# Attention: the maxima's matmuls as an even stream that runs two steps into the next group, their split and store in two portions by GpSimd and ScalarE

### What is the reference?

```python
attn = jnp.einsum('bhqd,bhkd->bhqk', q, k) * SCALE
pos = jnp.arange(N, dtype=jnp.float32)
diff = pos[None, :] - pos[:, None]
diff = jnp.where(diff > 0, 0.0, diff)
alibi = diff[None, :, :] * slopes[:, None, None] * MAX_BIAS
attn = attn + alibi[None]
w = jax.nn.softmax(attn, axis=-1)
out = jnp.einsum('bhqk,bhkd->bhqd', w, v)
```

### Which lines change?

GpSimd splits the maxima in two portions, those of heads 0 to 2 (24 columns) and of head 3 (8 columns), and also writes the diagonal blocks of the bias window; ScalarE copies the two transposes out of PSUM, and each portion has its own buffer, store and semaphore. TensorE issues two maximum matmuls in every step, at first 4 of a group ahead of the steps, so that the last two steps of a group carry the first four of the group after the next. The first portion is transposed at step 25 of the group before, the second at step 0 of the group itself, whose scores wait for its store from step 3 (head 3) on. The last key tile's weighing moves into steps 0 to 3 of the next group, and the copy of the finished sums to step 4.

```diff
-        negp = c.sb("c_negp", [P, 3, 32], BF16)
-        neg_rows = c.sb("c_neg_rows", [96, P], BF16)
+        negp = c.sb("c_negp", [P, 96], BF16)
+        rows_a = c.sb("c_rows_a", [3 * 24, P], BF16)
+        rows_b = c.sb("c_rows_b", [3 * 8, P], BF16)
...
-        LEAD = 30
+        AHEAD = 4
...
+            def store_a(g):
+                sp.wait_ge(s["m_copied"], 2 * g + 1)
                 sp.sem_inc(s["sp_begun"], 1)
                 for i in range(3):
-                    dst = qpack[MAX_ROW + i:MAX_ROW + i + 1, bass.ds(g % RING, 1)].rearrange("r o h (t q) -> r (o h t) q", q=P)
-                    sp.dma_start(dst, neg_rows[32 * i:32 * i + 32, :]).then_inc(s["m_stored"], 16)
-            store_max(0)
+                    dst = qpack[MAX_ROW + i:MAX_ROW + i + 1, bass.ds(g % RING, 1), 0:3].rearrange("r o h (t q) -> r (o h t) q", q=P)
+                    sp.dma_start(dst, rows_a[24 * i:24 * i + 24, :]).then_inc(s["a_stored"], 16)
...
+            store_a(0)
+            store_b(0)
+            store_a(1)
+            store_b(1)
             with sp.Fori(0, GROUPS - RING) as g:
-                store_max(g + 1)
                 sp.wait_ge(s["pv_done"], (g + 1) * QT + 1)
                 sp.sem_inc(s["sp_begun"], 1)
                 load_group(sp, g + RING, g)
-            with sp.Fori(GROUPS - RING, GROUPS - 1) as g:
-                store_max(g + 1)
-            sp.wait_ge(s["m_stored"], 48 * GROUPS + 16)
+                store_a(g + 2)
+                store_b(g + 2)
+            with sp.Fori(GROUPS - RING, GROUPS - 2) as g:
+                store_a(g + 2)
+                store_b(g + 2)
...
+            def center(g, h):
+                at = g % HEAD_GROUPS * HEADS_PER_GROUP + h
+                pool.tensor_scalar(window[:, h, 3 * P:4 * P], tri[:, :], s8[:, at:at + 1], None, ALU.mult).then_inc(s["center_done"], 1)
+            def split(g, part):
+                a, n, done = ((0, 24, s["split_a"]), (24, 8, s["split_b"]))[part]
+                parts = negp[:, 3 * a:3 * (a + n)].rearrange("p (i x) -> p i x", i=3)
+                step = lambda k: g * 4 + (2 * part + k)
+                pool.wait_ge(s["neg_ready"], g * 2 + (part + 1))
+                pool.tensor_copy(parts[:, 0, :], neg[:, a:a + n]).then_inc(s["neg_step"], 1)
+                pool.wait_ge(s["neg_step"], step(1))
+                pool.tensor_tensor(neg[:, a:a + n], neg[:, a:a + n], parts[:, 0, :], ALU.subtract).then_inc(s["neg_step"], 1)
+                pool.wait_ge(s["neg_step"], step(2))
+                pool.tensor_copy(parts[:, 1, :], neg[:, a:a + n]).then_inc(s["neg_done"], 1)
+                pool.wait_ge(s["neg_done"], g * 2 + part + 1)
+                pool.tensor_tensor(parts[:, 2, :], neg[:, a:a + n], parts[:, 1, :], ALU.subtract).then_inc(done, 1)
+            def negatives(g, following):
+                for h in range(2):
+                    if following:
+                        pool.wait_ge(s["maxs_free"], g * 64 + 16 * (h + 1))
+                        center(g + 1, h)
+                split(g, 0)
+                if following:
+                    center(g + 1, 2)
+                split(g, 1)
+                if following:
+                    center(g + 1, 3)
+            def values(g):
                 pool.wait_ge(s["pv_done"], g * QT + 1)
                 pool.tensor_copy(v_cur[:, :, :, 0:HEAD_DIM],
-                                 v_all[:, bass.ds(g, 1)].rearrange("p o k (h x) -> p (o k) h x", x=HEAD_DIM)).then_inc(s["v_ready"], 1)
...
-                pe.matmul(pmax[:, n % 2, :], q, k, start=True, stop=True).then_inc(s["maxs_ready"], 1)
-        def turn_max(pe, g):
-            pe.wait_ge(s["mp2"], g + 1)
-            pe.transpose(pmax[0:96, 0, 0:P // 2].bitcast(BF16), negp[:, :, :].rearrange("p i x -> p (i x)"),
+                                 v_all[:, g].rearrange("p k (h x) -> p k h x", x=HEAD_DIM)).then_inc(s["v_ready"], 1)
...
+            for g in range(GROUPS):
+                negatives(g, g + 1 < GROUPS)
+                values(g)
...
+        def max_tile(pe, g, n, first=False, turned=None):
+            h, qt, half = n // 16, n // 2 % 8, n % 2
+            if not (first and n < 2):
+                pe.wait_ge(s["maxs_free"], g * 64 + (n - 1))
+            if turned is not None:
+                pe.wait_ge(s["m_copied"], turned)
...
+        def turn_max(pe, g, part, free):
+            a, n, done = ((0, 24, s["split_a"]), (24, 8, s["split_b"]))[part]
+            pe.wait_ge(done, g + 1)
+            pe.wait_ge(s["maxs_free"], free)
+            pe.transpose(pmax[0:3 * n, 0, 0:P // 2].bitcast(BF16), negp[:, 3 * a:3 * (a + n)],
                          identb[:, :]).then_inc(s["m_turned"], 1)
-        def second_pass(pe, g, with_next):
+        def second_pass(pe, g, ahead, first=False):
             ring = g % RING
-            pe.wait_ge(s["m_stored"], (g + 1) * 48 + 16)
-            if with_next:
+            pe.wait_ge(s["a_stored"], (g + 1) * 48)
+            if ahead >= 1:
                 pe.wait_ge(s["pack_loaded"], (g + 2) * (16 * LOADS))
             for j in range(32):
                 kt, h = j // 4, j % 4
-                n0, n1 = (64 * j // LEAD, 64 * (j + 1) // LEAD) if with_next and j < LEAD else (0, 0)
-                max_tiles(pe, g + 1, n0, min(n0 + 1, n1), False)
+                if ahead >= 1 and j < 30:
+                    tiles, of = [AHEAD + 2 * j, AHEAD + 2 * j + 1], g + 1
+                elif ahead >= 2:
+                    tiles, of = [2 * (j - 30), 2 * (j - 30) + 1], g + 2
+                    if j == 30:
+                        pe.wait_ge(s["pack_loaded"], (g + 3) * (16 * LOADS))
+                else:
+                    tiles, of = [], None
+                turned = None
+                if j == 0:
+                    turn_max(pe, g, 1, (g + 1) * 64 + (AHEAD - 1) if ahead >= 1 else (g + 1) * 64)
+                    turned = g * 2 + 2
+                if ahead >= 1 and j == 25:
+                    turn_max(pe, g + 1, 0, (g + 1) * 64 + (AHEAD + 2 * j - 1))
+                    turned = g * 2 + 3
+                if tiles and turned is None:
+                    max_tile(pe, of, tiles[0])
+                if j == 3:
+                    pe.wait_ge(s["b_stored"], (g + 1) * 48)
                 pe.wait_ge(s["exp_done"], g * 32 + (j + 1))
...
+                if tiles and turned is not None:
+                    max_tile(pe, of, tiles[0], turned=turned)
+                if tiles:
+                    max_tile(pe, of, tiles[1])
                 if j >= 4:
                     weigh(pe, g, j // 4 - 1, j % 4)
-            if with_next:
-                turn_max(pe, g + 1)
-            for i in range(4):
-                weigh(pe, g, QT - 1, i)
+                elif not first:
+                    weigh(pe, g - 1, QT - 1, j)
...
+                if t == 14:
+                    turn_max(pe, 0, 0, 55)
+                for tile in range(4 * t, 4 * t + 4):
+                    max_tile(pe, 0, tile, first=True, turned=1 if tile == 56 else None)
...
-            turn_max(pe, 0)
+            pe.wait_ge(s["pack_loaded"], 2 * (16 * LOADS))
+            for n in range(AHEAD):
+                max_tile(pe, 1, n)
             pe.wait_ge(s["tri_split"], 4)
-            with pe.Fori(0, GROUPS - 1) as g:
-                second_pass(pe, g, True)
-            second_pass(pe, GROUPS - 1, False)
+            second_pass(pe, 0, 2, first=True)
+            with pe.Fori(1, GROUPS - 2) as g:
+                second_pass(pe, g, 2)
+            second_pass(pe, GROUPS - 2, 1)
+            second_pass(pe, GROUPS - 1, 0)
+            for i in range(4):
+                weigh(pe, GROUPS - 1, QT - 1, i)
...
+            def copy_a(g, first=False):
+                act.wait_ge(s["m_turned"], g * 2 + 1)
+                if not first:
+                    act.wait_ge(s["a_stored"], g * 48)
+                act.activation(rows_a[:, :], pmax[0:72, 0, 0:P // 2].bitcast(BF16), ACT.Copy).then_inc(s["m_copied"], 1)
...
+            def copy_sums(g):
+                act.activation(o_all[:, bass.ds(g, 1), :].rearrange("p o q -> p (o q)"), po[:, :], ACT.Copy).then_inc(s["o_copied"], 1)
+            def exponentials(g, following, first=False):
                 for j in range(32):
                     kt = j // 4
+                    if j == 0:
+                        copy_b(g, first)
+                    if following and j == 25:
+                        copy_a(g + 1)
+                    if j % 4 == 0 and not (first and kt < 2):
+                        act.wait_ge(s["pv_done"], g * QT + kt)
+                        if kt == 1:
+                            copy_sums(g - 1)
                     act.wait_ge(s["scores_ready"], g * 32 + (j + 1))
-                    if j % 4 == 0:
-                        if kt >= 2:
-                            act.wait_ge(s["pv_done"], g * QT + kt)
                     act.activation(probs[:, j % 8, :], pst[:, j % 2, :], ACT.Exp).then_inc(s["exp_done"], 1)
```

(136 more changed lines are left out.)

### What does the profiler show before the change?

The page is one execution under the profiler, slowest core; times in us unless marked ns, Lnnn a source line. Parts: engine busy times, 40 slices in busy tenths (PEclk is TensorE's granted clock), DMA queues, the critical chain, the costliest instruction groups (busy, mean ns, idle before and its releaser), DMA issues.

```text
span 1922.5 us, 23262 instructions
## 1 busy us (share of the span) xinstructions
PE 1317.9 (69%) x7288; PEld 577.6 (30%) x7288; DVE 1390.3 (72%) x1833; ACT 894.1 (47%) x900; POOL 863.9 (45%) x382
## 2 busy tenths in 40 slices
PE   4669999999999599999744373653837437284333
PEld 2233333333335467777211020210202112020101
DVE  7487777777761523233168989989899998989997
ACT  3205555555566222323437274462744637356342
POOL 5500000000000100000078889978899788988975
PEclk9789999999999689999766595855858668586756
DMA  5540110110000000000062522425224251422520
GB/s 176 132 90 1 33 32 15 17 32 1 1 1 1 24 12 19 19 16 14 4 253 97 219 69 99 162 90 219 69 108 154 101 207 69 147 111 93 199 77 11
DMA packets 56561, 153.47 MB, mean 80 GB/s; under 512 B 8805, under 2 KB 16534, under 8 KB 56198
## 3 DMA queue, kind: packets, MB, share of 16 engines
q1 hardware_dynamic: 56506, 152.80, 24.1%
HBM read 127.80 MB, written 24.77 MB: 79 GB/s over the span
## 4 chain that ended last, share of the span: by engine, by line
DVE 12%; PE 11%; issue 9%; POOL 9%; ACT 9%; DMA 2%; SPq 0%; DVEq 0%; POOLq 0%; ACTq 0%
DVE m_decay L1416 7%; PE m_aside L1079 5%; POOL xn L1329 4%; DVE early L1416 3%; ACT m_decay L1275 2%; POOL early L1329 2%; DVE m_prod L1436 2%; POOL m_prod L1339 1%; DMA m_du_rep<-du_scr 1%; PE m_aside L1106 1%; ACT L1275 1%; PE m_aside L1097 1%; PE m_aside L1114 1%; POOL m_soft L1345 1%; PE m_y L1137 1%
## 5 line engine op out<-in xcount | busy, mean ns | idle before, releaser
L1329 POOL TENSOR_TENSOR xn<-m_du_rep,m_b_rep 128x1024 f32<-128x1024 f32 x171 | 415.0, 2440 | 386.7 <-DMA m_du_rep<-du_scr 334.7
L1147 PE MATMUL m_y<-m_prod,m_ysel 128*32 128x512 f32 x1024 | 204.9, 944 | 374.5 <-DVE m_prod L1436 374.5
L1275 ACT ACTIVATE m_decay<-m_delta_rep,m_neg_a 128x1024 f32<-128x1024 f32 x256 | 284.9, 1116 | 354.7 <-DVE m_prod L1436 314.8
L521 ACT ACTIVATE c_probs<-c_pst 128x1024 f32<-128x1024 f32 x256 | 261.8, 1023 | 179.2 <-PE c_pst L443 178.8
L1416 DVE TENSOR_TENSOR_SCAN m_decay<-m_decay,xn 128x1024 f32<-128x1024 f32 x128 | 292.9, 2288 | 23.5 <-ACT m_decay L1275 18.2
L1436 DVE TENSOR_TENSOR m_prod<-m_decay,m_c_rep 128x1024 f32<-128x1024 f32 x192 | 234.8, 1223 | 31.1 <-PE m_y L1147 12.6
L539 DVE CUSTOM_DVE_ANT_0 c_junk<-c_pmax,c_window 128x512 bf16<-128x512 f32 x256 | 176.0, 691 | 96.1 <-PE c_pmax L416 88.1
L416 PE MATMUL c_pmax<-c_kpack,c_qpack 114*128 (+1 forms) x512 | 202.9, 402 | 45.4 <-DVE c_mx L539 16.2
L1329 POOL TENSOR_TENSOR early<-m_du_rep,m_b_rep 128x1024 f32<-128x1024 f32 x85 | 207.1, 2436 | 25.1 <-DVE m_decay L1416 21.2
L403 POOL COPY c_v_cur<-v_all 128x256 f32 x8 | 3.2, 400 | 472.4 <-PE c_po L463 472.4
L1147 PEld LDWEIGHTS m_y<-m_prod,m_ysel 128*32 128x32 f32 x1024 | 35.8, 147 | 537.5 <-DVE m_prod L1436 412.9
(11 more groups left out here) (165 smaller groups left out, 1624.1 us busy)
## 6 DMA issues: line engine op xcount, KB each, us to landing
m_delta_rep<-delta_scr SPq DMA_DIRECT2D x64, 512.0 KB, 7.0
m_du_rep<-du_scr SPq DMA_DIRECT2D x64, 512.0 KB, 7.7
m_b_rep<-bc_scr SPq DMA_DIRECT2D x32, 512.0 KB, 5.7
m_c_rep<-bc_scr SPq DMA_DIRECT2D x32, 512.0 KB, 6.4
delta_scr<-m_delta SPq DMA_DIRECT2D x16, 512.0 KB, 2.6
du_scr<-m_soft SPq DMA_DIRECT2D x16, 512.0 KB, 3.0
c_qpack<-parts_scr SPq DMA_DIRECT2D x72, 64.0 KB
c_kpack<-parts_scr SPq DMA_DIRECT2D x72, 64.0 KB
```

The source lines that it names most:

```text
L521: act.activation(probs[:, j % 8, :], pst[:, j % 2, :], ACT.Exp).then_inc(s["exp_done"], 1)
L1147: mm = pe.matmul(y[D_PER * j:D_PER * (j + 1), cut(n)], ysel[:, :], prod[:, (QUADS * Q + j) % RING_P, cut(n)], start=False, stop=True, skip ...
L1275: act.activation(decay[:, U % 2, :], delta_rep[:, r, :], ACT.Exp, scale=neg_a[:, K // BATCH % 2, p:p + 1]).then_inc(s["exp_done"], 1)
L1329: pool.tensor_tensor(drive[U % 3], du_rep[:, r, :], b_rep[:, sg, :], ALU.mult).then_inc(s["drive_done"], 1)
```

### How fast was the old version?

| | |
|---|---|
| median of 3 runs | 1925.53 us (1917.68 to 1927.05) |
| profiled execution, its own time | 1924.4 us |
| its span on the core | 1922.5 us |
| TensorE matmul busy | 1317.9 us (69%) |
| VectorE busy | 1390.3 us (72%) |
| ScalarE busy | 894.1 us (47%) |
| GpSimd busy | 863.9 us (45%) |
| mean granted TensorE clock | 0.806 of full speed |

### What was predicted before the run?

TensorE was taken to bound the attention stage: 4.6 us saved less 1.3 given back, net 3.3 at each of seven boundaries, 23 us, plus about 3 at the first group, 26 us in all, giving 1899 us, range 1887 to 1914.

### Did it help?

New time over old: 0.9885, so faster.

The changed kernel takes 1898.77 us (median of 7 runs, 1892.62 to 1909.5) against 1927.05 us for the kernel before (7 runs, 1917.68 to 1933.66): ratio 0.9885, 95% interval 0.9860 to 0.9909. Its profiled execution has a span of 1890.7 us at a mean granted clock of 0.813.

What follows compares the result with a forecast made beforehand.

Steps and rivals of the forecast that it cites:

- the gap at the group boundary: At each of seven group boundaries, TensorE's idle time and the half clock behind it should go, saving 4.6 us a boundary.
- The clock term: Behind each group boundary's wait, 3.22 us at granted clock 0.50 instead of 1.00 were said to cost about 1.6 us.
- The idle term: At the group boundary TensorE is idle 2.99 of 5.18 us, mostly 2.63 us waiting for a transfer after the last weighing.
- What was given back: Per boundary about 1.3 us: second transpose 0.26, waits for ScalarE's copy at steps 0 and 25 some 0.3 each, store 0.4.
- moving VectorE's split to GpSimd: Between two boundaries VectorE is busy 39.48 of 49.60 us and has slack, so this is worth nothing there by itself.
- The 3 us at the first group: At the first group of attention, whose store is waited for in the same way, about 3 us more should be saved.
- The rival: GpSimd's operations, transpose and copy come late twice a group, the maxima stop and the clock falls: 1935 us; slower has 0.06.

### Why was the prediction right, and which of its terms were not?

The forecast was 1899 us by 26 us saved in attention, and 1898.77 was measured. The profiled executions confirm the 26 (first exponential to last copy of sums 466.6 us before, 440.3 after). The mechanism was right. That the whole time agrees to 0.2 us is luck, for the seven runs of the changed kernel spread from 1892.62 to 1909.5 us, and the 26 itself came about by errors that cancel among its terms. In what follows, step j runs from the start of a group's exponential j to the start of the next.

**The main cause, forecast rightly: the gap at the group boundary.** Before, TensorE finished a group's scores, transposed the next maxima, did the last weighing and then waited for the stored maxima. With the change the store is done while TensorE works on. With this gap alone put back into the changed kernel a group took 61.09 us instead of 56.63: the gap is worth 4.46 us a group, more than the 3.97 by which the change as a whole shortened it from 60.60. The whole kernel then took 1929.84 us against 1918.68 for the kernel before beside it, no gain at all (ratio 1.0042, 0.9983 to 1.0100). So the other parts of the change together gain nothing while the gap is there.

**The clock term was mis-sized.** The prediction charged 1.6 us a boundary for the 3.22 us at half clock (0.50) that follow the gap, as if TensorE had set the pace all through them. From the first matmul behind the gap to the exponential of step 4 it took 7.69 to 7.97 us where the clock fell and 6.95 to 6.99 where it did not: the dip cost 0.85 us. One boundary of the kernel before kept its full clock unedited; all did when eleven extra matmuls kept TensorE busy through the gap. That kernel's group fell only from 60.60 to 60.39 us, since the extra matmuls outlasted the wait by 0.4 us at most boundaries. In steps 0 to 3 of the old order nothing was weighed, and VectorE's two maxima a step (0.69 us each) set a pace of 1.50 us at full clock, behind which part of the slower matmuls' time hid. The Trainium skill (TensorE: Matmul & The Clock Gate, section "HAM oscillation — how this bites in real kernels") reckons half of the throttled time as lost. By it the estimate would be 1.6 us here; the runs show about half of that.

**The idle term was read at the costliest boundary.** 2.99 us stood for all seven, but the one at 202 us is the longest: from the last exponential of a group to the first of the next it took 7.47 us there and 5.50 to 6.45 at the other six. At the second boundary TensorE was idle 0.36 + 1.93 = 2.29 us, and over all seven 2.33 us on the average.

**What made up for it: the weighing moved under VectorE's maxima.** The gap put back cost 4.46 us a group, close to the 4.6 that the prediction gave for idle time and clock, though these two come to only about 3.1. Most of the rest can be estimated: the last weighing took 1.93 us of TensorE's time by itself in the gap, while in steps 0 to 3 it adds only what a plain step with weighing (1.71 us) takes more than one without (1.50), 4 x 0.21 = 0.84 us; the move thus gives about 1.1 us. The prediction moved the weighing over the gap and gave this no price. No run tests it alone.

**What was given back was named rightly and sized about right.** The forecast was 1.3 us: the second transpose, the waits for ScalarE's copies and the second portion's store. Steps 0 and 25, in which the stream of maxima waits behind a transpose and its copy, take 2.5 and 2.4 us where a plain step takes 1.71, together 1.5 us more. The store cost nothing but 0.3 us once in eight groups: three steps do cover it. They are longer than was reckoned, too: 49.60 us were divided by 32 steps, but that window holds 29 exponentials, so a step took 1.71 us and not 1.55. Unforeseen, TensorE waits 0.6 to 0.8 us for VectorE at step 30, where VectorE starts the next group's first maximum 0.83 us after its last reduction (second boundary, 258.07 to 258.90); that the turn of its loop takes this time is likely, but not shown.

**A gain that was not forecast: the even stream.** Four steps a group carried three maximum matmuls and took 2.09 to 2.41 us; with two in each they take 1.71. Most of that goes into steps 25 and 30, which grew to 2.35 and 2.40, so steps 4 to 30 together fell by 0.47 us only. This is read from the traces; no run has the even stream alone.

**That moving VectorE's split to GpSimd is worth nothing by itself was right, and yet not the whole.** Alone in the old kernel it changed nothing (ratio 1.0000, 0.9975 to 1.0024). Put back on VectorE in the changed kernel it cost 1.6 us a group, 11 of attention's 26 us, because there the stream of maxima no longer stops at the boundary and the four operations of the split and a window block stand in its way (at step 30 TensorE was idle 1.61 us instead of 0.63, at step 23 the step took 0.66 us longer). The whole times point the same way, 1909.45 against 1904.21 us, but do not settle the size. The prediction treated the parts as additive; the relief counts only behind the removal of the gap.

**The 3 us at the first group did not come.** Its first portion was copied at 132.9 us, 7 us earlier than the maxima before (139.7), but its store was issued at 142.6 against 141.9: the queue that issues it first sent the loads of four groups and of later weights. Attention began at 148.42 us against 147.37; in a second execution of the changed kernel it began at 154.35, so the start scatters by more than the 3 us. These lines, the changed kernel's queue, show it:

```profile
140.74 1.76 SPq L60 DMA_DIRECT2D early<-in_experts_w  x4
142.61 2.62 SPq L370 DMA_DIRECT2D c_qpack<-c_rows_a  x3
```

**The sum as it came out in the two profiled executions:** seven group lengths -27.8 us (424.20 to 396.42) where -23 was forecast, the start +1.1 where -3 was forecast, the last group, which took over the weighing of the one before, +1.4 where nothing was, together -25.3 up to the last copy of sums. The other 6.5 us by which the profiled spans differ lie behind attention in unchanged code, whose length ran from 1294.3 to 1309.3 us in eight executions; no part of them is put down to the change. A group took 60.60 us before, not the 61.0 of the forecast: the first interval between two transposes also holds the start of attention.

The rival, that four dependent GpSimd operations would come too late and stop the stream twice a group (1935 us), did not come true: they take about 0.2 us each, and none of the sixteen transposes waited for GpSimd.

### What carries over to other kernels?

A store that the next block waits for is best taken out of the boundary by starting part of it early and letting the consumer ask for the rest as late as it can; here three steps of 1.7 us cover a store's landing. Price a clock dip by what the stretch behind it takes at either clock, not by the length of the dip alone, for another engine may set the pace there. When a gap is filled to test it, check that the filler ends with the wait. And read the idle time of a repeated boundary at several of its repeats. An engine's relief can be worth nothing while a gap gives it time to catch up, and 11 of 26 us once the gap is gone: test the parts both alone and taken out.

### What did the runs show of the hardware that was not expected?

The granted clock did not fall behind every gap of the same kind: in the kernel before it stayed at 1.00 behind a wait of 1.91 us at 450 us, and fell to 0.50 behind waits of 1.93 and 2.63 us at 268 and 207 us. It fell at six of its seven boundaries, and with nothing but the split and the window blocks moved to GpSimd at three of the first six, where all waits were 1.89 to 1.93 us long. The small split operations cost GpSimd little more than VectorE (0.19 to 0.21 us against 0.17 on 8 columns), but a 128x128 window block takes it 0.60 us against 0.28. The table loads before the exponential went from eight to one, 1283 ns each, with hardly an effect of their own. At six of the seven boundaries before, ScalarE still waited for the scores behind the load (0.96 us at the second); only at the last did the exponential follow the load at once, as it does behind the one load of the changed kernel. The changed kernel with the gap put back is as slow as before with one load. The Trainium skill gives the same 1283 ns (ScalarE activation tables: per-element evaluation and per-set limits, section "What a function is on this engine").
